# First expert layer of a decoder: fp32 products become triples of fp32r products, silu in PSUM, transposed down products, gates spread by TensorE

**Profiler page.** How to read it: one execution, slowest core, us unless ns; L and a number is a source line. 1 busy time by engine, 2 the same in 40 slices (tenths; PEclk the granted TensorE clock), 3 DMA queues, 4 the chain that set the end, 5 groups by cost and what they waited for, 6 DMA issues and landing times.

```text
span 1105.8 us, 18855 instructions
## 1 busy us (share of the span) xinstructions
PE 1004.9 (91%) x6528; PEld 814.0 (74%) x6528; DVE 713.2 (64%) x1640; ACT 591.8 (54%) x1324; POOL 315.7 (29%) x277
## 2 busy tenths in 40 slices
PE   5778899999999999999999999988999967699774
PEld 3454788988888898898888889874677744467454
DVE  4843878878877887887887788741211166543596
ACT  3433766766676676676667667630433313255341
POOL 7203033323314323332331433300312146200120
PEclk9989999999999999999999999999899988799797
DMA  4000001011110100101111010000455700374000
GB/s 137 2 29 28 29 30 55 28 46 38 36 47 28 56 28 30 53 28 48 35 40 43 28 56 28 1 1 1 133 150 159 229 4 2 112 216 121 1 1 17
DMA packets 25579, 59.44 MB, mean 54 GB/s; under 512 B 2980, under 2 KB 16292, under 8 KB 25540
## 3 DMA queue, kind: packets, MB, share of 16 engines
q1 hardware_dynamic: 25540, 58.91, 17.2%
HBM read 58.44 MB, written 0.46 MB: 53 GB/s over the span
## 4 chain that ended last, share of the span: by engine, by line
PE 78%; DVE 12%; issue 4%; ACT 3%; POOL 1%; DMA 1%; DVEq 0%; POOLq 0%; SPq 0%; ACTq 0%
PE psum L1318 12%; PE psum L1310 6%; PE psum L1326 6%; PE psum L1328 6%; PE psum L1327 6%; PE psum L1312 6%; PE psum L1311 6%; PE psum L1455 5%; PE psum L1443 5%; DVE work L945 2%; PE psum L1400 2%; PE psum L1416 2%; PE psum L1495 2%; PE psum L1515 2%; DVE pTB_lo L961 2%
## 5 line engine op out<-in xcount | busy, mean ns | idle before, releaser
L945 DVE TENSOR_REDUCE work<-psum 128x1 f32<-128x500 f32 x336 | 224.7, 676 | 104.0 <-PE psum L1312 104.0
L683 ACT ACTIVATE work<-psum,work 128x500 f32<-128x500 f32 x336 | 223.0, 678 | 46.2 <-DVE work L947 46.2
L1318 PEld LDWEIGHTS psum<-ident_sb,work 128*125 128x125 f32 x1344 | 194.1, 188 | 22.6
L1318 PE MATMUL psum<-ident_sb,work 128*125 128x128 f32 x1344 | 196.7, 273 | 0.0
L1310 PE MATMUL psum<-cT_hi,q_hi 128*128 128x500 f32 x336 | 152.6, 454 | 10.9 <-ACT work L683 8.7
L690 ACT ACTIVATE pTB_hi<-psum 125x512 fp32r<-125x512 f32 x192 | 111.3, 598 | 79.3 <-PE psum L1318 76.8
L1312 PE MATMUL psum<-cT_hi,q_lo 128*128 128x500 f32 x336 | 131.0, 390 | 0.0
L1311 PE MATMUL psum<-cT_lo,q_hi 128*128 128x500 f32 x336 | 130.7, 389 | 0.0
L690 ACT ACTIVATE pTA_hi<-psum 125x512 fp32r<-125x512 f32 x144 | 86.1, 598 | 72.8 <-PE psum L1318 72.2
L961 DVE TENSOR_TENSOR pTB_lo<-psum,pTB_hi 125x512 fp32r<-125x512 f32 x192 | 119.8, 679 | 5.1 <-ACT pTB_hi L690 5.1
L501 POOL CAST cn_hi<-craw 125x768 fp32r<-125x768 f32 x32 | 26.4, 824 | 221.7 <-PE psum L1328 120.2
(11 more groups left out here) (238 smaller groups left out, 1769.1 us busy)
## 6 DMA issues: line engine op xcount, KB each, us to landing
craw<-ctx_in SPq DMA_DIRECT2D x16, 750.0 KB
ctraw<-ctxT_in SPq DMA_DIRECT2D x16, 750.0 KB, 4.2
ect<-ctxT_in SPq DMA_DIRECT2D x16, 750.0 KB, 6.7
ecr<-ctx_in SPq DMA_DIRECT2D x16, 672.0 KB
w1s<-w_in SPq DMA_DIRECT2D x8, 256.0 KB, 3.3
w2s<-w_in SPq DMA_DIRECT2D x8, 256.0 KB, 2.9
ecr<-ctx_in SPq DMA_DIRECT2D x16, 78.0 KB
fw_sb<-fw_in SPq DMA_DIRECT2D x2, 512.0 KB, 5.0
```

Of the source, the lines that this page charges most:

```text
L683: A.activation(prow[t % 2][:, c * CW:(c + 1) * CW], bank[c][:, 0:CW], ACT.Exp, bias=nmax[:, t % 2:t % 2 + 1], accum_out=csum[:, t, c:c + 1 ...
L945: V.reduce_max(cmax[:, t % 2, c:c + 1], bank[c][:, 0:CW], AX.X).then_inc(chunk_max, 1)
L1318: ins = T.transpose(bank[3 + c][0:KW, j * P:(j + 1) * P], prow[t % 2][:, (CB * c + j) * KW:(CB * c + j + 1) * KW], ident[:])
```

**Timings so far.**

| what | value |
|---|---|
| median of 3 runs | 1105.17 us (1103.36 to 1105.89) |
| the profiled execution, its own time / its span | 1107.58 us / 1105.8 us |
| busy over the span | PE 1004.9, DVE 713.2, ACT 591.8, POOL 315.7 us |
| stretch 787 to 800 us, busy | PE 13.00, DVE 4.75, ACT 7.34, POOL 0.76 us; granted clock 1.00 |
| stretch 800 to 890 us (most of the first experts), busy | PE 88.04, DVE 11.46, ACT 27.55, POOL 19.29 us; granted clock 1.00; 166 GB/s |
| stretch 779 to 787 us (first up products) | PE 8.00 us; granted clock 0.75 |

**Task.**

```python
h = x.reshape(-1, d)                       # 896 tokens x 128
logits = h @ Wg.T
scores, idx = jax.lax.top_k(logits, 2)
scores = jax.nn.softmax(scores.astype(jnp.float32), axis=-1).astype(x.dtype)
up = jnp.einsum('nd,edf->enf', h, W1)      # 8 experts, 128 -> 512
act = jax.nn.silu(up)
out = jnp.einsum('enf,efd->ned', act, W2)  # 512 -> 128
sel = jnp.take_along_axis(out, idx[:, :, None], axis=1)
y = jnp.sum(scores[:, :, None] * sel, axis=1)
```

**Change tried.** The up products become three fp32r products each: weights and inputs are split into a rounded high part and a low remainder, and high x high, high x low and low x high are summed in PSUM. Silu is written back into the PSUM bank; ScalarE (three of four) or VectorE (one of four) copies it out as the high part of the hidden values, and VectorE subtracts to make the low part. The down products have W2 as the stationary operand and 448 hidden columns as the moving one, again three fp32r products, accumulated over four feature chunks; their output has features on partitions. Each expert's gates are therefore spread over the partitions by 8 transposes of a broadcast column and copied to SBUF by ScalarE, and VectorE multiplies by them. GpSimd splits the weights and sums the experts in YT; at the end 8 transposes bring YT back and VectorE adds it to X. The order is up(g), down(g - 2) over 32 chunks. One of the four sets of keys that were loaded during the experts is now loaded after the last down product. Several load and chain semaphores are merged.

```diff
+        CHUNKS, LAG, HR = E0 * FC, 2, 3
...
+            for e in range(2, E0):
+                s = e % 2
+                sp.wait_ge(w_lo, 2 * (e - 2) + 1)
+                nc.sync.dma_start(w1s[s][:], a["w1"][e]).then_inc(we_loaded[s], DMA)
...
+                if s:
+                    load_keys(e // 2 - 1)
+                    load_rows(e // 2 - 1)
+            sp.wait_ge(down_psum, 2 * CHUNKS)
             load_keys(RING - 2)
             load_rows(RING - 2)
...
+            def split_w1(e):
+                s = e % 2
+                pool.wait_ge(we_loaded[s], 2 * DMA * (e // 2 + 1))
+                if e >= 2:
+                    pool.wait_ge(up_psum, 2 * FC * (e - 1))
+                G.tensor_copy(w1h[s][:], w1s[s][:]).then_inc(w_hi, 1)
+                pool.wait_ge(w_hi, 2 * e + 1)
+                G.tensor_tensor(w1l[s][:], w1s[s][:], w1h[s][:].bitcast(F32), ALU.subtract).then_inc(w_lo, 1)
...
+            def hi_of(n):
+
+                g, h = n // 2, n % 2
+                if n % 4 == 3:
+                    return
+                if g >= HR:
+                    act.wait_ge(down_psum, 2 * (g - HR) + h + 1)
+                act.wait_ge(up_act, n + 1)
+                A.activation(h_hi[g % HR][:, h, :], bank[n % 4][:, 0:HCOLS], ACT.Copy).then_inc(h_hi_act, 1)
+
+            def silu(n):
+                act.wait_ge(up_psum, n + 1)
+                A.activation(bank[n % 4][:, 0:HCOLS], bank[n % 4][:, 0:HCOLS], ACT.Silu).then_inc(up_act, 1)
+
+            def spread_gate(e):
+                for h in range(2):
+                    act.wait_ge(wb_psum, 2 * e + h + 1)
+                    if e >= 2:
+                        act.wait_ge(down_scaled, 2 * (e - 2) + h + 1)
+                    A.activation(wb[e % 2][:, HALF * h:HALF * (h + 1), :],
+                                 bank[6 + h][:].rearrange("p (a b) -> p a b", b=SLOT)[:, :, 0:SEQ], ACT.Copy).then_inc(wb_ready, 1)
+
+            for g in range(CHUNKS + LAG):
+                if g < CHUNKS:
+                    for n in range(2 * g, 2 * g + 2):
+                        silu(n)
+                    for n in range(2 * g, 2 * g + 2):
+                        hi_of(n)
+                if g == 3:
+                    act.wait_ge(gap0, 1)
+                    A.activation(gate0["e"][:], gate0["d"][:], ACT.Exp).then_inc(gap0_exp, 1)
+                if g >= LAG and (g - LAG) % FC == FC - 1:
+                    spread_gate((g - LAG) // FC)
...
+            def split_hidden(g):
+                for h in range(2):
+                    n = 2 * g + h
+                    o, hi, lo = bank[n % 4][:, 0:HCOLS], h_hi[g % HR][:, h, :], h_lo[g % HR][:, h, :]
+                    if g >= HR:
+                        dve.wait_ge(down_psum, 2 * (g - HR) + h + 1)
+                    if n % 4 == 3:
+                        dve.wait_ge(up_act, n + 1)
+                        V.tensor_copy(hi, o).then_inc(h_hi_dve, 1)
+                        dve.wait_ge(h_hi_dve, n // 4 + 1)
+                    else:
+                        dve.wait_ge(h_hi_act, 3 * (n // 4) + n % 4 + 1)
+                    V.tensor_tensor(lo, o, hi.bitcast(F32), ALU.subtract).then_inc(h_lo_ready, 1)
...
+            def scale_expert(e):
 
                 for h in range(2):
+                    dve.wait_ge(down_psum, 2 * FC * e + 2 * FC - 1 + h)
+                    dve.wait_ge(wb_ready, 2 * e + h + 1)
+                    if e >= 2:
+                        dve.wait_ge(down_added, 2 * (e - 2) + h + 1)
+                    o = ytmp[h] if e else halves(YT, h)
+                    V.tensor_tensor(o, half_bank(4 + h), wb[e % 2][:, HALF * h:HALF * (h + 1), :], ALU.mult).then_inc(down_scaled, 1)
+
+            for g in range(4, CHUNKS + LAG):
+                if g == 4:
+                    weights0()
+                if g < CHUNKS:
+                    split_hidden(g)
+                if (g - LAG) % FC == FC - 1:
+                    scale_expert((g - LAG) // FC)
...
+            def up(g):
+                e, f = g // FC, g % FC
+                if f == 0:
+                    pe.wait_ge(w_lo, 2 * e + 1)
+                for h in range(2):
+                    n = 2 * g + h
+                    if g == 0:
+                        pe.wait_ge(z_lo_ready, h + 1)
+                    if n >= 4:
+                        pe.wait_ge(h_lo_ready, n - 3)
+                    o, w = bank[n % 4][:, 0:HCOLS], slice(f * P, (f + 1) * P)
+                    x_hi, x_lo = (t[:, HALF * h:HALF * (h + 1), :].rearrange("p a b -> p (a b)") for t in (z_hi, z_lo))
+                    T.matmul(o, w1h[e % 2][:, w], x_hi, start=True, stop=False)
+                    T.matmul(o, w1h[e % 2][:, w], x_lo, start=False, stop=False)
+                    T.matmul(o, w1l[e % 2][:, w], x_hi, start=False, stop=True).then_inc(up_psum, 1)
+
+            def spread_gates(e):
+                pe.wait_ge(gate0_ready, 1)
+                if e:
+                    pe.wait_ge(wb_ready, 2 * e)
                 for t in range(PAIRS):
+                    ins = T.transpose(bank[6 + t // 4][:, (t % 4) * P:(t % 4 + 1) * P], gate0["w"][:, t, e:e + 1].to_broadcast([P, P]), ident[:])
+                    if t % 4 == 3:
+                        ins.then_inc(wb_psum, 1)
+
+            def down(g):
+                e, f = g // FC, g % FC
+                if f == 0:
+                    pe.wait_ge(w_lo, 2 * e + 2)
+                for h in range(2):
+                    if f == 0 and e:
+                        pe.wait_ge(down_scaled, 2 * (e - 1) + h + 1)
+                    pe.wait_ge(h_lo_ready, 2 * g + h + 1)
+                    o, hi, lo = bank[4 + h][:, 0:HCOLS], h_hi[g % HR][:, h, :], h_lo[g % HR][:, h, :]
+                    T.matmul(o, w2h[e % 2][:, f, :], hi, start=(f == 0), stop=False)
+                    T.matmul(o, w2h[e % 2][:, f, :], lo, start=False, stop=False)
+                    T.matmul(o, w2l[e % 2][:, f, :], hi, start=False, stop=(f == FC - 1)).then_inc(down_psum, 1)
...
+            for g in range(CHUNKS + LAG):
+                if g < CHUNKS:
+                    up(g)
+                if g >= LAG:
+                    down(g - LAG)
+                    if (g - LAG) % FC == FC - 2:
+                        spread_gates((g - LAG) // FC)
+            for t in range(PAIRS):
+                if t % HALF_TILES == 0:
+                    pe.wait_ge(down_added, 2 * (E0 - 2) + t // HALF_TILES + 1)
+                ins = T.transpose(bank[2 + t // 4][:, (t % 4) * P:(t % 4 + 1) * P], tile(YT, t), ident[:])
+                if t % 4 == 3:
+                    ins.then_inc(back_psum, 1)
```

More of the change, by code:

```diff
@@ L199, in build @@
         sR = ExitStack()
-        ect = [[sb(f"ect{s}_{i}", [P, KEYS], F32, sR) for i in range(2)] for s in range(RING - 1)]
-        ecr = [[sb(f"ecr{s}_{i}", [KW, KB, D], F32, sR) for i in range(2)] for s in range(RING - 1)]
+        ect = [[sb(f"ect{s}_{i}", [P, KEYS], F32, sR) for i in range(2)] for s in range(RING - 2)]
+        ecr = [[sb(f"ecr{s}_{i}", [KW, KB, D], F32, sR) for i in range(2)] for s in range(RING - 2)]
+        CHUNKS, LAG, HR = E0 * FC, 2, 3
+        with ExitStack() as early:
+            h_hi = [sb(f"h_hi{s}", [P, 2, HCOLS], F32R, early) for s in range(HR)]
+            h_lo = [sb(f"h_lo{s}", [P, 2, HCOLS], F32R, early) for s in range(HR)]
+        ect.append([sb(f"ect{RING - 2}_{i}", [P, KEYS], F32, sR) for i in range(2)])
+        ecr.append([sb(f"ecr{RING - 2}_{i}", [KW, KB, D], F32, sR) for i in range(2)])
         sC = ExitStack()
         wgT = sb("wgT_sb", [P, E0], scope=sC)
+        z_hi = sb("z_hi", [P, BATCH, SEQ], F32R, sC)
+        z_lo = sb("z_lo", [P, BATCH, SEQ], F32R, sC)
+        wb = [sb(f"wb{s}", [P, BATCH, SEQ], F32, sC) for s in range(2)]
+        w1h, w1l = ([sb(f"{n}{s}", [P, F0], F32R, sC) for s in range(2)] for n in ("w1h", "w1l"))
+        w2h, w2l = ([sb(f"{n}{s}", [P, FC, D], F32R, sC) for s in range(2)] for n in ("w2h", "w2l"))
         w1s = [sb(f"w1s{s}", [P, F0], scope=sC) for s in range(2)]
         w2s = [sb(f"w2s{s}", [P, FC, D], scope=sC) for s in range(2)]
-        hact = [sb(f"hact{s}", [P, FC, BATCH, SLOT], scope=sC) for s in range(2)]
-        ytmp = [WVO[:, 4 * s:4 * s + 4, :] for s in range(2)]
+        ytmp = [wvo_flat[:, h * HCOLS:(h + 1) * HCOLS].rearrange("p (a b) -> p a b", b=SEQ) for h in range(2)]
         def gate_buffers(scope, tag, ne):
@@ L306, in build @@
         wc_loaded, we_loaded = sem("wc_loaded"), two("we_loaded")
-        lg0_psum, lg0_ready = sem("lg0_psum"), sem("lg0_ready")
+        lg0_psum = sem("lg0_psum")
         gap0, gap0_exp, gate0_ready = sem("gap0"), sem("gap0_exp"), sem("gate0_ready")
@@ L310, in build @@
             sem("up_psum"), sem("up_act"), sem("down_psum"), sem("down_scaled"), sem("down_added"))
-        wd_loaded = sem("wd_loaded")
+        w_hi, w_lo = sem("w_hi"), sem("w_lo")
+        z_hi_ready, z_lo_ready = sem("z_hi_ready"), sem("z_lo_ready")
```

(174 more changed lines are left out.)

17 lines of the change are left out of this document (4 added, 13 removed).

**Estimate beforehand.** TensorE was taken to pace the first expert stage: its work falls from 109 to 88 us, a gain of 21, less 12 given back (boundaries 7, start 1.5, filling 1.5, end 2), net 9 to 10; 1095 us, range 1086 to 1104.

**Outcome.** New time over old: 0.9937, so faster.

| kernel | median us | runs | ratio to the kernel before, 95% interval |
|---|---|---|---|
| before | 1105.17 (1103.06 to 1106.14) | 5 | |
| after | 1098.01 (1096.44 to 1099.32) | 5 | 0.9937 (0.992 to 0.9955) |

The account below looks back on a forecast made before the run.

Parts of the forecast that it names:

- The price of the products: First expert stage, TensorE: 448 columns cost about 0.205 us, so the 384 added fp32r products take 79 us.
- The gate transposes: First expert stage, TensorE: 64 gate transposes cost about 9 us, going by 13.7 us for 96.
- The work saved: First expert stage: TensorE's work falls from 109 to 88 us, a gain of 21.
- The filling of the pipeline and the Exp table: First expert stage: filling the pipeline and the Exp table among the silus give back 1.5 us.
- TensorE stays the pacer: Per expert, TensorE needs 11 us against ScalarE's 8.7 and VectorE's 7.2, so it paces in the mean.
- TensorE idle for one us at each of seven boundaries: Expert boundaries: first down product waits for VectorE's scaling, behind the newest chunk's split and ScalarE's gate copies; 7 us.
- The start: Ahead of the first product of the expert stage: input split and router cost about 1.5 us.
- The end: End of the expert stage: scale, add, transpose and add to X cost 2 us more.
- The way in which the time could have ended above 1105 us: Four up banks: chunk's path doesn't overlap, 3.5 us instead of 2.5; 34 steps take 119, kernel near 1117; slower 0.09.

**Why the prediction was right, and which of its terms were off.**

The main cause of the measured gain is TensorE's work: the first expert stage was bound by it, and in the main it still is. From the first up product to the end of the last down product the fp32 products took 109.62 us. The fp32r triples with the gate transposes take 98.77 us, and only 88.60 us when the orders of VectorE and ScalarE are turned so that no down product waits; the kernel then takes 1087.68 instead of 1098.01 us. So the change saves 21.0 us there (109.62 - 88.60) and gives back 10.2 at the seven expert boundaries and 5.0 at the two ends of the stage. That leaves 5.9 of the 8.3 us between the two profiled executions; the other 2.4 lie outside the stage.

Where the 21 us come from shows in the spacing of TensorE's rows. In the kernel before, the 16 up products of two experts took 12.03 us and their 64 down products 14.29 (each product stands as two records):

```profile
835.24 12.19 PE L1443 MATMUL psum<-work,w1s 128*128 128x448 f32 x32
847.27 14.45 PE L1455 MATMUL psum<-w2s,hact 128*128 128x128 f32 x128
861.56 12.19 PE L1443 MATMUL psum<-work,w1s 128*128 128x448 f32 x32
```

Now 192 fp32r products do the up products of the eight experts and 192 the down products, 38.9 us each at 0.2025 us (the 12 products of a feature chunk take 2.43). The up products thus fell by 9.2 us, from 48.1, and the down products by 18.3, from 57.2; the gate transposes cost 7. The down products lost more because they were turned as well: by an estimate from the same rows, 64 fp32 products of 448 columns would have taken 48.1 us, so turning them gives 9.1 us, most of which the gate transposes eat, and the triple 9.2. No run puts the down products back by themselves.

- The price of the products, taken as 384 of 448 columns at 0.205 us, by the spacing of narrower and wider ones in the cross attention: right. They start 0.20 us apart (835.57 and 835.77 us in the changed kernel), so a triple takes 0.61 us, where one fp32 product took 0.75. By the Trainium skill, page "FP8 and Floating Point Precision", section "TensorE Precision Notes", true fp32 takes four passes through the array. The trace nearly agrees: 0.75 is 3.7 times 0.20. Three fp32r products save a fifth of one fp32 product.
- The gate transposes, taken at about 9 us by busy time: a little high. Eight of them keep TensorE from the next product for 0.79 us (829.47 to 830.26), and the product after them takes 0.09 us more, so 7 us in all.
- The work saved, taken at 21 us, 109 less 88: the size came out, partly by luck. Without waits an expert takes 10.57 us, so eight take 84.6, not 88. The filling of the pipeline and the Exp table, taken at 1.5 us, was too small by nearly as much: 4.0 us of the 88.60 are left for the start of the stage. In the changed kernel its first 15 products, at a granted clock of 0.50 (1.2 GHz), took 5.74 us instead of 3.04, and TensorE waited 0.6 us for the gates. The stage before began at 0.50 as well (778.42 to 783.10 us), within its 109.62 us.
- TensorE stays the pacer: right. Putting the up products back to one fp32 product each, with nothing else moved but the reload of their weights, brought the kernel back to 1105.64 us. That is 7.6 us of the 9.2 worked out above; the wait at a boundary shrank from 1.13 to 0.84 us.
- TensorE idle for one us at each of seven boundaries, since an expert's first down product waits until VectorE has scaled the expert before: the right place and too small. It measured 1.3 us in the timeline, and turning both orders gave 10.3 us (1098.01 - 1087.68), not 7. Of the two reasons given, the scaling behind the split of the newest feature chunk into high and low parts was the one that ended the wait: with the scaling first the kernel took 1093.46 us, with only the gate copies earlier it took 1099.1. The gate copies bind only once the scaling has moved.
- The start, 1.5 us for the input split and the router ahead of the first up product: it took 2.4 us. The router's 16 short products ran there at a granted clock of 0.50 and took 3.42 us; in the kernel before they lay among the up products and took 1.85.
- The end, 2 us: it took 1.9 us to the first statistics of the next layer norm and 0.7 us more for the second half.
- The way in which the time could have ended above 1105 us, a feature chunk's path through silu, copy and subtraction that doesn't overlap and takes 3.5 us, did not come about: a chunk takes 2.43 us where TensorE doesn't wait, and 12.02 / 4 = 3.0 us with everything.

The forecast, 1095 us, was 3 us low; its own terms give a gain of 9 us, and it took 10. On the footing used above it had 19.5 us saved from the first up to the last down product and 10.5 given back; measured are 21.0 and 15.2, so 5.9 instead of 9. The term that was off most is the wait at the boundaries, 10.2 us and not 7. That the forecast came as near as it did owes something to luck: in the profiled executions 2.4 us of the gain lie outside the stage and in no term of the prediction, 1.5 of them at a second router whose work is the same in both kernels.

**What to carry to other kernels.**

Three fp32r products in place of one fp32 product of the same columns gained here because TensorE bound the stage, and only by a fifth of a product's time (0.61 against 0.75 us), so each new wait of TensorE weighs: seven waits at expert boundaries took back 10 of 21 us. When an idle engine takes on new work, look not at its busy share but at the order of its queue: here the operation that frees an accumulator had to stand ahead of work for a later step, and the operand it needs had to be made in an earlier slack. A wait marked "issue" or put down to an engine that had long been done is read from the timeline: what ended just before the product started.

**What the runs showed of the hardware.**

- The granted clock of TensorE differs at places that the change doesn't touch. After the stage TensorE runs only two sets of eight transposes in 10.4 us (one set in 7.8 us before the change), and the rotation products that follow start at a granted clock near a half (1.2 GHz): 0.51 from 889.05 to 895.20 us after, from 895.85 to 899.20 before. Their 16 records took 9.29 and 7.88 us. The difference is not seen further on: from the first rotation product to the second router it is 142.97 us after and 142.84 before. That router's 16 products took 1.95 us in the kernel after and 3.57 in the one before, which is why the stretch from the first rotation product to the end is 1.5 us shorter. The stretches that hold them (length, then the busy us of TensorE's products, its weight loads, VectorE, ScalarE and GpSimd, each with its count; granted clock, DMA share, GB/s):

```profile
1032.02:1033.82 1.80, 1.80 (x16) 1.80 (x17) 0.00 (x0) 0.00 (x0) 0.00 (x0) 1.00 0.02 5
```

```profile
1038.69:1042.12 3.43, 3.43 (x16) 3.43 (x17) 0.00 (x0) 0.00 (x0) 0.00 (x0) 0.50 0.00 0
```

  The first is of the kernel after, the second of the one before. All four variants of the changed kernel have the 1.95 us too, that with the up products put back as well; of the kernel before there is only one profile, so whether it always loses these 1.6 us stays open.
- Silu from PSUM into PSUM took 529 ns for 448 columns, into SBUF 544 ns in the kernel before. The Trainium skill, page "ScalarE: Activation LUTs", section "Step-by-step: what each stage is for", calls PSUM the faster destination for ScalarE. The trace agrees, by 3%; a copy of 448 columns from PSUM into SBUF took 545 ns in the kernel after.
